# Attention scores of one gated block on Trainium2: 32x64 tiles become 64x64, and q is laid apart eightfold

## The chip, the cores and the metric

The kernel runs on one core of a Trainium2 chip, in one launch. The metric is the time of the execution on the device in microseconds (us). TensorE multiplies, ScalarE takes exponentials, VectorE and GpSimd do the elementwise work, and SyncE (SP) issues nearly all copies.

## The reference, cut to what matters

32 sequences of 128 rows and 128 features pass a gated cross attention with 16 heads of 8 features, then a gated feed-forward part of 512 hidden features whose output is turned into a count of spikes. All numbers are float32.

```python
qh = proj(layernorm(x), Wq, bq)        # 16 heads of 8
kh = proj(ctx, Wk, bk); vh = proj(ctx, Wv, bv)
z = einsum('bhqd,bhkd->bhqk', qh, kh) / sqrt(8)
z = where(tril(ones(T, T)), z, -inf)
attn = softmax(z, axis=-2)             # over the queries
x = x + tanh(g_xattn) * (einsum('bhqk,bhkd->bhqd', attn, vh) @ Wc.T + bc)
h = square(relu(layernorm(x) @ W_fc.T)) @ W_proj.T
x = x + tanh(g_ffn) * spikes(h) / 5    # 5 steps of a leaky threshold
```

## The kernel before

**Layout.** q and k are held transposed, features on the 128 partitions. A reordering of the weights puts a head's 8 features 4 partitions apart, so that 32 partitions hold 4 heads (SHARE = 4, GROUPS = 4). Since a product over 32 partitions would add the four heads up, q is "laid apart": `q_apart[:, ring, j, :]` has zeros except on the partitions of head j of each group of partitions. With it, one matmul over 32 partitions of k gives the scores of one head only.

**Units.** One sequence is two units p = 0, 1 of 8 heads each; `scores(u)` (L571) writes a unit into two of the four banks of `s_ps`, keys on the partitions and queries along the rows. First 4 bf16 matmuls add the causal mask from `tri` (L591), in tiles of 64 rows by 64 columns of the array, 256 columns of queries each. Then 8 fp32 matmuls (L600), each two passes and so 16 in the trace, add k times q in tiles of 32 rows by 64 columns. Four tiles at a time have array rows and columns of their own: two groups of 32 rows (b = 0, 1; different banks) by two groups of 64 columns (place = 0, 1). Keys of the lower half see all 128 queries (2 heads: 256 columns), those of the upper half only 64 (128 columns).

**What follows a unit.** VectorE takes the negated maxima over the queries (`maxes`, L860: L865 and L867). ScalarE takes 8 pairs of exponentials with their sums (`exps`, L352, in the trace an ACTIVATE and a read of the accumulator each). The unit u + 2 overwrites the bank of unit u: `scores` waits for `exp_done`.

**The loop.** TensorE's order in iteration s is written out by hand: scores(2s + 2), attend(s - 1) (L615, tiles of 128 rows by 32 columns), turn_x2 (L633, every second iteration), expand (L645, 128x128), scores(2s + 3), contract (L658), mix_heads (L624), and one of project_q, project_k, project_v (L559) and turn_x for a group of 4 sequences to come. ScalarE's order is exps(2s), exps(2s + 1), and from s = 4 on `rectify` (L360), the ReLU of what expand wrote.

**Where q is laid apart.** For sequences 0 and 1 VectorE does it, `q_here` (L959): SHARE operations over 128 columns each (L964), with the mask of head j in `head_scale`. For all others `q_of` writes `q_full` (L845), and SP copies it: `spread_q(g)` (L279), SHARE copies for a group of 4 sequences (L289), issued in iteration s = 4g - 3, wanted by the first unit of group g; spread_q(0) covers sequences 2 and 3. `q_apart` is a ring of two groups. Its zeros are written once, by VectorE (L930) and GpSimd (L449).

**The start.** VectorE's order: zeros (L930), `reorder` (L937), statistics (L820), q_here(0), stats_of(1), maxes(0), maxes(1), q_here(1), q_of(0), v_of(0), maxes(2). TensorE: fillers (L666), scores(0), scores(1), the projections of q and v, scores(2), project_k(1), project_v(1), turn_x(1), scores(3).

Of the kernel before, what the change touches and what calls it, by code (L numbers as in the profile page):

```python
# [11 lines left out]
B = 32  # L12
T = 128
# [11 lines left out]
HALF = T // 2  # L25
# [8 lines left out]
NG = B // G  # L34


ROWS = 32
SHARE = 4
GROUPS = H // SHARE
UNIT = 2  # L40
UNITS = B * GROUPS // UNIT
QRING = 2


# [6 lines left out]
def spike_levels():  # L51

    def spikes(y):
        mem, n = 0.0, 0
        for _ in range(STEPS):
            mem = BETA * mem + y - (THRESHOLD if mem > THRESHOLD else 0.0)
            n += mem > THRESHOLD
        return n  # L60

    levels = []
    for j in range(1, STEPS + 1):
        below, above = 0.0, 4.0 * THRESHOLD
        for _ in range(80):
            y = 0.5 * (below + above)
            below, above = (below, y) if spikes(y) >= j else (y, above)
        levels.append(below)
    return levels


def gated_block_kernel(nc, x, ctxT, w_qkv, vectors, w_late, out):
    with ExitStack() as ctx:
        def sb(name, shape, dt=F32):
            return ctx.enter_context(nc.sbuf_tensor(name, shape, dt))

        def pb(name, shape):
            return ctx.enter_context(nc.psum_tensor(name, shape, F32))
# [12 lines left out]
        bk_col, bq_col = bias_cols[:, 0:1], bias_cols[:, 1:2]  # L91
        head_scale = sb("head_scale", [D, SHARE])
        late_sb = sb("late_sb", [128, D + FF + FF])
# [33 lines left out]

        q_apart = sb("q_apart", [D, QRING, SHARE, PG * T])

# [25 lines left out]

        s_ps = pb("s_ps", [128, GROUPS, 512])
        a_ps = pb("a_ps", [128, 512])
        m_ps = pb("m_ps", [128, 512])  # L160
        f_ps = pb("f_ps", [128, 512])
# [86 lines left out]
        out_tok = out.rearrange("b t d -> t b d")  # L248
        SPREAD = 16 * SHARE
        LEVELS = spike_levels()  # L250
# [10 lines left out]
        def scores_of(p):  # L261
            return s_ps[:, p * UNIT:(p + 1) * UNIT, :]
# [7 lines left out]
        def _(sp):  # L270
# [8 lines left out]
            def spread_q(g):  # L279
# [7 lines left out]
                c = slice(0 if g else 2 * T, PG * T)  # L287
                for j in range(SHARE):
                    sp.dma_start(q_apart[j:D:SHARE, g % QRING, j, c], q_full[j:D:SHARE, g % 2, c])\  # L289
                        .then_inc(q_spread[g % 2], 16)  # L290
# [233 lines left out]
        def _(pe):  # L524
# [46 lines left out]
            def scores(u):  # L571

                s, p = u // 2, u % 2
                g, at = s // PG, (s % PG) * T
                if p == 0 and s == 0:
                    pe.wait_ge(q0_ready, 1)
                elif p == 0 and s == 1:
                    pe.wait_ge(q0_ready, 2)  # L580
                elif p == 0 and s == 2 or s % PG == 0 and p == 0:
                    pe.wait_ge(q_spread[g % 2], (g // 2 + 1) * SPREAD)
                if p == 0 and s % PG == 0:
                    pe.wait_ge(k_ready, g + 1)
                if u >= 2:
                    pe.wait_ge(exp_done, u - 1)
                for place in range(2):
                    for b in range(UNIT):
                        half = slice(b * HALF, (b + 1) * HALF)
                        diag = scores_of(p)[place * HALF:(place + 1) * HALF, b, :].rearrange("p (j q) -> p j q", q=T)  # L590
                        pe.matmul(diag[:, :, 0:HALF], ident_bf[half, half], tri[half, :], start=True, stop=False,  # L591
                                  skip_group_check=True)
                for high in range(2):
                    for b in range(UNIT):
                        rows = slice((b * UNIT + p) * ROWS, (b * UNIT + p + 1) * ROWS)
                        keys = k_all[rows, s * T + high * HALF:s * T + (high + 1) * HALF]
                        for place in range(2):
                            j = 1 - place if high else place
                            dst = scores_of(p)[place * HALF:(place + 1) * HALF, b, :].rearrange("p (j q) -> p j q", q=T)
                            m = pe.matmul(dst[:, 2:4, 0:HALF] if high else dst[:, 0:2, :], keys,  # L600
                                          q_apart[rows, g % QRING, j:SHARE:2, at + high * HALF:at + T],
                                          start=False, stop=True, skip_group_check=True)
                m.then_inc(scores_ready, 1)

# [83 lines left out]
            idle(s_ps[:, 2, :], 5)  # L688
            pe.wait_ge(mask_ready, 1)
            scores(0)  # L690
            pe.wait_ge(xn1_ready, 2)
            for i in range(1, PG):
                m = pe.transpose(m_ps[:, i * T:(i + 1) * T], xn1[:, i, :], ident[:])
            m.then_inc(xn1_turned, 1)
            pe.wait_ge(bias_ready, 1)
            scores(1)
            pe.wait_ge(xn1_t_ready, 2)
            pe.matmul(f_ps[:, T:], wq, xn1_t[:, T:], start=True, stop=True).then_inc(q_projected, 1)
            project_v(0)
            idle(n_ps[:], 2)  # L700
            for s in range(MAIN):
                fill(s)
                scores(2 * s + 2)
                if s >= 1:
                    attend(s - 1)
                if s == 0:
                    project_k(1)
                    project_v(1)
                    turn_x(1)
                if s == 1:  # L710
                    centre_wfc()
                if s >= 3 and s % 2 == 1:
                    turn_x2((s - 3) // 2)
                if s >= 4:
                    expand((s - 4) // 2, s % 2)
                fill(s)
                scores(2 * s + 3)
                if s >= 5:
                    contract((s - 5) // 2, (s - 5) % 2)
                if s >= 1:  # L720
                    mix_heads(s - 1)
                g = s // PG + 1
                if s % PG == 0 and g < NPG:
                    project_q(g)
                elif s % PG == 1 and 2 <= g < NPG:
                    project_k(g)
                elif s % PG == 2 and 2 <= g < NPG:
                    project_v(g)
                elif s % PG == 3 and g + 1 < NPG:
                    turn_x(g + 1)  # L730
# [418 lines left out]
```

## Time and profile before

| | us |
|---|---|
| median of 3 runs | 233.6 |
| lowest and highest run | 228.35, 234.63 |
| the profiled execution, its own time | 229.08 |
| its span | 227.1 |
| TensorE, ScalarE, VectorE, GpSimd busy | 211.8, 190.6, 182.5, 121.9 |
| exponentials of ScalarE (L352) | 165.7 |
| scores (L600) and masks (L591) on TensorE | 56.3, 19.4 |

The profile comes from one execution. Busy times are of the span of 227.1 us, and a busy TensorE is not one at its peak. The chain of waits is what ended last, followed back from the last instruction, at each step to what released it. "Idle before" is an engine's own pause ahead of a group, with what ended it.

### The profile page before, as it was taken

The numbers are of one execution on the slowest core, as the hardware profiler recorded it, in microseconds if no ns is written. First come the engines' busy times: TensorE is split into PE (matmuls) and PEld (weight loads), VectorE is DVE, ScalarE is ACT, GpSimd is POOL, SyncE is SP. The second block draws the span as 40 slices with busy tenths as digits, with TensorE's granted clock in tenths as the row PEclk, the third lists the DMA queues.
The fourth block names the chain that finished last, engine by engine and source line by source line (L and its number), as shares of the span: only waits on it lengthen the run. The fifth ranks groups of instructions, "written<-read, shape, count | busy, mean of one in ns | idle before, by whom it ended". The sixth has DMA issues, their size and how long they took to land.

```text
span 227.1 us, 8740 instructions
## 1 busy us (share of the span) xinstructions
PE 211.8 (93%) x3160; PEld 146.7 (65%) x3164; DVE 182.5 (80%) x546; ACT 190.6 (84%) x1069; POOL 121.9 (54%) x259
## 2 busy tenths in 40 slices
PE   7998989899999999999999999999999998889984
PEld 3455556567666676667667676667667676667873
DVE  5797967666879987988879987988888887767775
ACT  3198999989898989989898989999898989999620
POOL 4583382558434774658634764668544344545510
PEclk9999999999999999999999999999999999999999
DMA  5993100010001000010001000110001000000012
GB/s 160 313 325 135 46 4 3 1 49 0 3 6 47 26 26 4 23 49 9 21 3 48 25 26 4 27 46 22 6 4 52 25 25 3 26 0 27 0 26 69
DMA packets 8666, 9.73 MB, mean 43 GB/s; under 512 B 944, under 2 KB 6448, under 8 KB 8496
## 3 DMA queue, kind: packets, MB, share of 16 engines
q1 hardware_dynamic: 8480, 8.98, 12.4%
q8 instruction: 25, 0.41, 0.8%
q10 hardware_dynamic: 144, 0.20, 0.2%
q14 instruction: 17, 0.14, 0.2%
HBM read 5.11 MB, written 2.10 MB: 32 GB/s over the span
## 4 chain that ended last, share of the span: by engine, by line
PE 56%; ACT 29%; issue 6%; DVE 4%; DMA 3%; SPq 1%; DVEq 0%
ACT probs L352 28%; PE s_ps L600 14%; PE f_ps L645 12%; PE a_ps L615 10%; PE s_ps L591 5%; PE n_ps L658 3%; PE m_ps L559 3%; PE n_ps L633 2%; DMA q_apart<-q_full 2%; DMA ctx_all<-in_ctxT 1%; DVE count L919 1%; PE n_ps L742 1%; PE a_ps L624 1%; PE f_ps L545 1%; PE s_ps L666 1%
## 5 line engine op out<-in xcount | busy, mean ns | idle before, releaser
L352 ACT ACTIVATE probs<-s_ps,neg_max 128x128 f32<-128x128 f32 (+1 forms) x512 | 165.7, 386 | 1.5 <-DVE neg_max L867 1.3
L352 ACT ACTIVATION_READ_ACCUMULATOR probs<-s_ps,neg_max 128x1 f32 x512 | 129.1, 253 | 0.0
L865 DVE TENSOR_REDUCE neg_max<-s_ps 128x4 f32<-128x512 f32 x64 | 44.2, 691 | 26.6 <-PE s_ps L600 26.1
L600 PE MATMUL s_ps<-q_apart,k_all 32*64 32x256 f32 (+1 forms) x1024 | 56.3, 334 | 0.0
L476 POOL TENSOR_TENSOR inv_sum<-inv_row,head_here 128x32 f32<-128x32 f32 x32 | 7.7, 241 | 71.3 <-DVE inv_row L874 71.3
L600 PEld LDWEIGHTS s_ps<-q_apart,k_all 32*64 32x64 f32 x1024 | 32.6, 131 | 15.9
L645 PE MATMUL f_ps<-x_t,wfc_c 128*128 128x256 f32 x112 | 30.2, 392 | 0.0
L658 PE MATMUL n_ps<-late_sb,hidden 128*128 128x128 f32 x208 | 30.1, 288 | 0.0
L360 ACT ACTIVATE relu<-f_ps 128x512 f32<-128x512 f32 x28 | 16.8, 601 | 15.5 <-PE f_ps L645 15.5
L591 PEld LDWEIGHTS s_ps<-tri,ident_bf 64*64 64x64 bf16 x256 | 7.3, 103 | 34.4 <-ACT probs L352 25.1
L615 PE MATMUL a_ps<-probs,v_pad 128*32 128x64 f32 (+1 forms) x1024 | 27.8, 249 | 0.5 <-DVE x_all L883 0.5
L493 POOL TENSOR_TENSOR hidden<-relu 128x512 f32<-128x512 f32 x27 | 28.1, 1041 | 0.0
L658 PEld LDWEIGHTS n_ps<-late_sb,hidden 128*128 128x128 f32 x208 | 25.2, 191 | 4.5 <-issue 4.5
L591 PE MATMUL s_ps<-tri,ident_bf 64*64 64x256 bf16 x256 | 19.4, 293 | 8.4 <-ACT probs L352 7.0
L919 DVE SCALAR_TENSOR_TENSOR count<-current,count 128x256 f32<-128x256 f32 x52 | 26.6, 512 | 0.1
L867 DVE TENSOR_REDUCE neg_max<-s_ps 128x4 f32<-128x256 f32 x64 | 26.5, 414 | 0.0
L615 PEld LDWEIGHTS a_ps<-probs,v_pad 128*32 128x32 f32 x1024 | 22.6, 109 | 6.0 <-issue 5.8
L485 POOL TENSOR_TENSOR v_pad<-v_all,inv_sum 128x128 f32<-128x128 f32 x64 | 24.7, 408 | 2.5
L645 PEld LDWEIGHTS f_ps<-x_t,wfc_c 128*128 128x128 f32 x112 | 19.0, 190 | 2.7
L456 POOL TENSOR_TENSOR x_all<-x_all,vectors_sb 128x128 f32<-128x128 f32 x32 | 18.4, 575 | 1.8 <-DVE vectors_sb L985 1.8
L883 DVE SCALAR_TENSOR_TENSOR x_all<-a_ps,tanh_gates,x_all 128x128 f32<-128x128 f32 x32 | 11.2, 350 | 7.4 <-PE a_ps L624 7.4
L624 PE MATMUL a_ps<-late_sb,attn_t 128*128 128x128 f32 x64 | 12.9, 283 | 0.6 <-DVE attn_t L878 0.6
(139 smaller groups left out, 265.0 us busy)
## 6 DMA issues: line engine op xcount, KB each, us to landing
out<-x_all SPq DMA_DIRECT2D x15, 128.0 KB, 1.8
q_apart<-q_full SPq DMA_DIRECT2D x28, 64.0 KB, 1.9
ctx_all<-in_ctxT SPq DMA_DIRECT2D x1, 1536.0 KB, 15.4
late_sb<-in_w_late SPq DMA_DIRECT2D x1, 576.0 KB, 8.0
ctx_all<-in_ctxT SPq DMA_DIRECT2D x2, 256.0 KB, 5.1
x_all<-in_x SPq DMA_DIRECT2D x1, 256.0 KB, 6.9
qkv_sb<-in_w_qkv ACTq DMA_DIRECT2D x1, 193.0 KB, 2.9
x_all<-in_x SPq DMA_DIRECT2D x1, 192.0 KB, 4.3
```

Of the source, the lines that this page charges most:

```text
L352: e = act.activation(probs[s % 2][:, start:start + w], src, ACT.Exp, bias=neg_max[:, s % 2, c:c + 1], accum_out=row_sum[:, s % 2, c:c + 1])
L456: pool.tensor_tensor(seq(s), seq(s), bc_row, ALU.add).then_inc(bias_added, 1)
L485: m = pool.tensor_tensor(dst, v_all[:, s, :].rearrange("p (r a d) -> p r a d", a=2, d=ND), inv_sum[:, high, :, :].unsqueeze(3).to_broadcas ...
L493: pool.tensor_tensor(hidden[:, part, :], relu[:, part, :], relu[:, part, :], ALU.mult).then_inc(hidden_ready, 1)
L591: pe.matmul(diag[:, :, 0:HALF], ident_bf[half, half], tri[half, :], start=True, stop=False, skip_group_check=True)
L600: m = pe.matmul(dst[:, 2:4, 0:HALF] if high else dst[:, 0:2, :], keys, q_apart[rows, g % QRING, j:SHARE:2, at + high * HALF:at + T], start ...
L615: m = pe.matmul(o_ps[32 * tile:32 * tile + 32, high * HALF:], v_pad[s % 2][:, at:at + 32], probs[s % 2][:, start:start + w], start=(not hi ...
L645: m = pe.matmul(f_ps[:, i * G * T:(i + 1) * G * T], wfc_c[:, c * 128:(c + 1) * 128], x2_t[:, f % 2, :], start=True, stop=True)
L658: m = pe.matmul(spike_ps[:, i * D:(i + 1) * D], hidden[:, part, (n * G + i) * T:(n * G + i + 1) * T], wproj[:, part * 2 + n, :], start=(pa ...
L865: dve.tensor_reduce(of_unit[:, 0, :, p, :], blocks[:, :, 0:2, :], AX_X, ALU.max, negate=True)
L867: dve.tensor_reduce(of_unit[:, 1, :, p, :], blocks[:, :, 2:4, 0:HALF], AX_X, ALU.max, negate=True).then_inc(max_ready, 1)
L919: m = dve.scalar_tensor_tensor(out=count[:], in0=current[:], scalar=LEVELS[j], in1=count[:], op0=ALU.is_gt, op1=ALU.add)
```

## The change

A group of partitions now holds 8 heads on 64 partitions (SHARE = 8, so GROUPS = 2). The score matmuls take k and q_apart on 64 partitions (rows b * HALF on), and unit p picks the heads 4p to 4p + 3 of each half by the index j. Which heads a unit has, and where in `s_ps` they stand, stays the same; so do the number of matmuls and their columns. What grows with SHARE: q_apart has 8 planes instead of 4 (both memsets twice as long a row), q_here issues 8 operations, spread_q 8 copies of 16 partitions instead of 4 of 32, and head_scale has 8 columns. The semaphore counts of the copies (SPREAD) follow. `s_ps` keeps its four banks under another name for the number.

```diff
-ROWS = 32
-SHARE = 4
+SHARE = 8
 GROUPS = H // SHARE
 UNIT = 2
-UNITS = B * GROUPS // UNIT
...
-        s_ps = pb("s_ps", [128, GROUPS, 512])
+        s_ps = pb("s_ps", [128, 2 * UNIT, 512])
...
                 for high in range(2):
                     for b in range(UNIT):
-                        rows = slice((b * UNIT + p) * ROWS, (b * UNIT + p + 1) * ROWS)
+                        rows = slice(b * HALF, (b + 1) * HALF)
                         keys = k_all[rows, s * T + high * HALF:s * T + (high + 1) * HALF]
                         for place in range(2):
-                            j = 1 - place if high else place
+                            j = 4 * p + (1 - place if high else place)
                             dst = scores_of(p)[place * HALF:(place + 1) * HALF, b, :].rearrange("p (j q) -> p j q", q=T)
                             m = pe.matmul(dst[:, 2:4, 0:HALF] if high else dst[:, 0:2, :], keys,
-                                          q_apart[rows, g % QRING, j:SHARE:2, at + high * HALF:at + T],
+                                          q_apart[rows, g % QRING, j:4 * p + 4:2, at + high * HALF:at + T],
                                           start=False, stop=True, skip_group_check=True)
```

## Rows read from the trace of the kernel before

**Rows 1.** The page: busy time of the engines, and the granted clock by slices.
```profile
PE 211.8 (93%) x3160; PEld 146.7 (65%) x3164; DVE 182.5 (80%) x546; ACT 190.6 (84%) x1069; POOL 121.9 (54%) x259
...
PEclk9999999999999999999999999999999999999999
```
**Rows 2.** Chain of waits, 111 to 120 us: start us, us, what.
```profile
113.17 0.30 PE s_ps L591 x4
...
115.08 1.07 PE f_ps L645 x4
...
119.41 0.30 PE s_ps L591 x4
```
**Rows 3.** Costliest groups on the page: busy, mean ns | idle before, releaser.
```profile
L360 ACT ACTIVATE relu<-f_ps 128x512 f32<-128x512 f32 x28 | 16.8, 601 | 15.5 <-PE f_ps L645 15.5
```
**Rows 4.** Chain of waits, 150.5 to 158 us.
```profile
154.20 0.23 PE s_ps L591 x4
154.43 0.81 PE s_ps L600 x16
```
**Rows 5.** Chain of waits over the whole span: first and last L600 of the loop.
```profile
37.25 0.81 PE s_ps L600 x16
...
205.24 0.81 PE s_ps L600 x16
```
**Rows 6.** The same chain: L645 behind its own tile shape; bf16 ahead of fp32.
```profile
147.09 0.88 PE f_ps L645 x4
...
221.01 0.55 PE m_ps L772 x5
221.56 0.91 PE s_ps L765 x8
```
**Rows 7.** Weight loads, groups by line and shape: busy, mean ns | idle before.
```profile
L600 PEld LDWEIGHTS s_ps<-q_apart,k_all 32*64 32x64 f32 x1024 | 32.6, 131 | 15.9
...
L645 PEld LDWEIGHTS f_ps<-x_t,wfc_c 128*128 128x128 f32 x112 | 19.0, 190 | 2.7
```
**Rows 8.** Timeline of the start: start us, us, engine, line [idle before, releaser].
```profile
1.27 0.91 DVE L930 MEMSET q_apart<- 128x1024 f32 x1 [0.16 <-issue]
...
3.46 0.29 DVE L820 BATCH_NORM_STATS2 stats<-x_all 128x6 f32<-128x128 f32 x1 [0.80 <-DMA x_all<-in_x]
...
8.12 1.36 DVE L964 TENSOR_SCALAR q_apart<-n_ps,bias_cols,head_scale 128x128 f32<-128x128 f32 x4 [0.88 <-PE n_ps L687]
...
15.42 1.81 POOL L449 MEMSET q_apart<- 128x2048 f32 x1
...
19.00 0.46 POOL L456 TENSOR_TENSOR x_all<-x_all,vectors_sb 128x128 f32<-128x128 f32 x1 [1.77 <-DVE vectors_sb L985]
```
**Rows 9.** The chain of the whole span, its start.
```profile
15.00 0.53 SPq L289
...
16.85 4.43 DMA q_apart<-q_full
...
26.46 7.67 ACT probs L352 x47
```
**Rows 10.** The page's DMA issues: count, KB each, us to landing.
```profile
ctx_all<-in_ctxT SPq DMA_DIRECT2D x1, 1536.0 KB, 15.4
```
**Rows 11.** Line L289, the copies of spread_q: duration ns min/median/max, first and last start.
```profile
L289 SPq DMA_DIRECT2D q_apart<-q_full x32: 458/594/1723, 15.0 to 175.3; - x32
...
DMA to landing us min/median/max: 1.7/2.1/4.4
```
**Rows 12.** Timelines of VectorE, TensorE and SP around the copies.
```profile
23.64 0.74 DVE L845 TENSOR_SCALAR q_full<-m_ps,bias_cols 128x512 f32<-128x512 f32 x1
...
31.87 0.30 PE L591 MATMUL s_ps<-tri,ident_bf 64*64 64x256 bf16 x4 [0.49 <-ACT probs L352]
...
46.27 3.36 SPq L289 DMA_DIRECT2D q_apart<-q_full  x4
...
55.94 0.30 PE L591 MATMUL s_ps<-tri,ident_bf 64*64 64x256 bf16 x4
```

## The prediction

> **What bounds the kernel now.** I read the page first: TensorE is busy for 93% of the span, ScalarE for 84% [rows 1]. Such shares only say that two engines share the work, so the chain of waits comes next. In its steady part it alternates between them. One period runs from 113.17 to 119.41 us, 6.24 us: when ScalarE has freed a score buffer, TensorE writes the masks (L591), the scores (L600), the attention of the sequence before (L615) and one half of the feed-forward expansion (L645); its result releases ScalarE's rectification (L360), and only behind that, in ScalarE's order, come the exponentials whose end releases the next unit [rows 2]. So what TensorE saves between the release and L645's end shortens the period one for one, as long as ScalarE still idles before L360. It does so for 15.5 us in all, over 27 times [rows 3]. That is the cover for any saving there: about 0.55 us a period.
>
> In every fourth period, the one with project_v, the chain stays on TensorE through two units, the second of which starts at 154.20 with no wait before it [rows 4]. From 37.25 to 205.24 us there are 34 rows of L600 on the chain [rows 5]; the other units of this part lie beside ScalarE's work. 34 is therefore the multiplier of a saving per unit.
>
> **The change, part by part.**
>
> *The seam between masks and scores.* Both then use 64x64 tiles, where L600 now has 32x64. Neither count nor columns change: 4 mask matmuls and 16 passes of scores (8 matmuls, two passes each; half have 256 columns, half 128). What does the seam cost? Two readings. First, where the chain stays on TensorE, masks take 0.23 and scores 0.81 us, 1.04 together [rows 4]. The streaming in it: five bf16 passes of 256 columns take 0.55, so 0.11 for the masks if their four tiles run together; fp32 passes of 256 columns take 0.88/4 = 0.22 and of 128 columns 0.91/8 = 0.11, so 2 x 0.22 + 2 x 0.11 = 0.66 for the scores, four tiles together [rows 6]. That leaves 1.04 - 0.77 = 0.27 us for two times "first weights loaded with nothing to hide them, and the array run empty", 0.135 each. One of the two goes. Second, L645 takes 1.07 us behind the 128x32 tiles of L615 [rows 2] and 0.88 behind L633, which has its own tile shape [rows 6]: 0.19 for such a seam with 128 columns of weights. A load of 128 columns takes 190 ns against 131 for 64 [rows 7], so 0.06 less here: 0.13. I take 0.125. The change of type from bf16 to fp32 at this seam costs nothing by itself: 0.91 us for eight fp32 passes right behind five bf16 ones is eight times 0.11 [rows 6].
>
> 34 x 0.125 = 4.25 us saved. Bounds: nothing if the seam stays, 34 x 0.19 = 6.5 if it is worth what L645's is. The period falls to about 6.12 us, and ScalarE's idle time of 15.5 us covers all of it. The seam out of the scores into the next tile shape stays as it is, and VectorE's maxima are nowhere on the chain in this part.
>
> A rule bears on this. The row: masks and scores leave 0.27 us that is not streaming [rows 4, 6]. The Trainium skill ("TensorEngine Tiling (Array Packing)", Key Properties) says that a change of tiling mode drains the array while a change of tile does not; by that rule the seam goes, as by the rows. Another speaks against part of it: "TensorE: Matmul & The Clock Gate", Part 3, "What overlaps and what doesn't", lets a weight load overlap running matmuls only when the row group differs. The masks' tiles take all rows, so the scores' first load would stay exposed: the result of the second rival below. The trace disagrees: the scores have four rounds of loads on the same rows, and four exposed ones at 0.06 would not fit in 0.81 - 0.66 = 0.15.
>
> *q laid apart at the start.* q_here(0) and q_here(1) issue eight VectorE operations instead of four. Four take 1.36 us at 0.40 each, a pitch of 0.32 [rows 8], so each call grows by 4 x 0.32 = 1.3 us. Nothing hides it. The first ends at 10.8 instead of 9.48; TensorE's fillers end before 9.5 already, so unit 0, its maxima and the first exponentials come 1.2 us later (its seam gives 0.1 back). The second call waits behind maxes(1), so starts 1.1 later and ends 2.4 later. Behind it in VectorE's queue stand q_of(0), v_of(0) and maxes(2), and unit 2 and ScalarE's third group of exponentials wait for them: 2.4 us later too.
>
> *Copies.* q_of(0) releases spread_q(0): eight copies instead of four, of half the rows each. SP's first issue moves from 15.00 to 17.4. Issues follow at a pitch of (16.85 - 15.00)/3 = 0.62 us [rows 9], so the eighth starts at 17.4 + 7 x 0.62 = 21.7. The fourth landed 4.43 us after its issue at 16.85 [rows 9], while the load of 1.5 MB still ran (15.4 us to landing, from its issue at 5.2 until 20.6) [rows 10]; later ones land after 2.1 at the median [rows 11]. So 23.8 instead of 21.28, 2.5 us later, and unit 4 waits for it. That is longer than the 2.4 that ScalarE is late. Units 4 and 5 give 0.25 back, so the exponentials that start at 26.46 [rows 9] start 2.3 us later. From there to 37 us ScalarE runs without a pause and returns nothing. **Start: +2.3 us.**
>
> spread_q(1): q_full is ready at 24.38, then at 26.7; the eighth issue at 26.7 + 4.3 = 31.0, landed at 33.1; unit 8 wants it at 31.87 [rows 12], then 34.2. Hidden, with 1.1 us to spare. spread_q(2) to (7): first issue at 46.27, the eighth at 50.6, landed at 52.7; wanted at 55.94 [rows 12]. Hidden, though four copies take 3.36 us in that group where 2.4 is usual: one issue was 1 us longer, and two such would still fit. Behind these issues stand SP's stores, for which only the kernel's end waits, and the last spread_q is issued at 175.3 at the latest [rows 11], some 50 us before it.
>
> *Zeroing and weights.* VectorE's memset (0.91 us, L930) doubles; 0.80 us of idle time before the first statistics (L820) take all but 0.1 of it, and TensorE's L545 covers that rest [rows 8]. GpSimd's memset (1.81 us, L449) doubles; it waits 1.77 us for VectorE right behind it (L456) [rows 8], and VectorE is 2.3 us later itself. The reordering of weights and bias has the same sizes: nothing.
>
> **Sum** against the profiled execution of 229.1 us: 229.1 - 4.25 + 2.3 = 227.2, 0.8% less. The runs shown spread from 228.35 to 234.63 around a median of 233.6, and the profiled execution lies at their low end. On the median the same 1.9 us give 231.7. What a measurement of this kernel can tell from no change is about 2%.
>
> **The rivals.**
> - *The seam stays* (the chip does not treat the pair as one stream, or what I call a seam is a fixed cost of a new group). For it: no row shows two groups of small tiles of one shape in a row. Against: L645's 0.88 against 1.07. Then 229.1 + 2.3 = 231.4, +1.0%; on the median 235.9. Chance 0.15.
> - *Only the emptying is saved, the first weights stay exposed*: 0.065 a unit, 34 x 0.065 = 2.2; 229.1 - 2.2 + 2.3 = 229.2, no change. Chance 0.12.
> - *More is saved* than I see: 0.19 a unit with the start as reckoned gives 229.1 - 6.5 + 2.3 = 224.9, -1.8%; over 2% needs a cheaper start as well. Chance 0.08.
> - *Slower: the copies come late.* Place: spread_q(g) before the first unit of a group. If an issue of 16 rows took as long as the slowest seen, 1.72 us [rows 11], the eighth would start at 46.3 + 7 x 1.72 = 58.3, land at 60.4, and each of seven groups would lose 4.5 us, some 30 in all. It decides from a mean of (55.9 - 46.3 - 2.1)/7 = 1.07 us an issue; the median is 0.59. Chance 0.05.
> - *Slower: fp32 tiles of 64 rows don't run four together.* The scores' 0.66 would double: 34 x 0.66 = 22 us. Against: the masks' four tiles of this very shape need only 0.23 us [rows 4], and L615's tiles use all 128 rows. Chance 0.04.
>
> **How the numbers follow.** The forecast has 0.56. Its own range is -3.5 to 0 us around 229.1. The range asked for takes the first three rivals in: from 225 to 232 beside the profiled execution, 229.5 to 236.5 beside the median; as the new runs may fall anywhere in the spread of the old, 226 to 236.5. Faster by over 2% (4.6 us) needs the third rival and more: 0.07. Slower by over 2%: the last two and a start that costs twice what I say: 0.11. Within 2%: 0.82.
>
> **What would show it.** On the chain, masks 0.23 and scores 0.81 become 0.92 together, with scores starting about 0.11 to 0.16 us behind the masks; the period near 6.12 us; ScalarE's idle time before L360 down by some 3.5 us. At the start, two groups of eight VectorE operations of 2.6 us, eight SP issues, unit 4 at 23.8. Wrong if unit 4 starts before 23, if unit 8 waits for a copy, if TensorE's granted clock, at its upper level throughout by the page [rows 1], falls in the pause of 1.4 us before unit 0, or if the pair still takes 1.04.

## The result and the profile after

The changed kernel takes 226.31 us at the median of 7 runs (225.01 to 227.64), the kernel before 229.4 us at the median of 7 (227.88 to 234.63). The ratio is 0.9888, 95% interval 0.9853 to 0.9924: a gain of 1.1%, 2.6 us. The ratio compares only executions at the usual clock: the kernel before now and then takes over 232 us, in later runs always at a low mean granted clock (0.971 to 0.982), and with these executions its median is 3.1 us above the changed kernel's. Two of the three times shown ahead of the prediction were above 233 us; their clock is not on record. In three later sets of runs the kernel before had medians of 229.44, 229.11 and 229.68 us. The profiled executions, at mean clocks of 1.000 and 0.999, took 229.08 and 226.31 us, 2.8 apart.

The page of the changed kernel: busy time of the engines, then the costliest groups (busy, mean ns | idle before, releaser).

```profile
PE 201.3 (90%) x3164; PEld 143.2 (64%) x3164; DVE 188.6 (84%) x554; ACT 190.5 (85%) x1069; POOL 124.8 (56%) x259
...
L359 ACT ACTIVATE relu<-f_ps 128x512 f32<-128x512 f32 x28 | 16.8, 601 | 11.4 <-PE f_ps L644 11.4
```

TensorE is busy for 10.5 us less, but most of that lies beside ScalarE's work. What counts is ScalarE's idle time ahead of its rectification: 11.4 us where it was 15.5 [rows 1, 3].

The chain of waits in the same stretch, 111 to 120 us (start us, us, what):

```profile
113.20 0.30 PE s_ps L590 x4
113.50 0.65 PE s_ps L599 x16
...
114.95 1.07 PE f_ps L644 x4
...
119.28 0.30 PE s_ps L590 x4
```

The period is 6.08 us instead of 6.24 [rows 2]: the scores behind the masks take 0.65 instead of 0.81, all else in the chain is as before. And the chain in the period with project_v, 150 to 158 us:

```profile
153.11 0.23 PE s_ps L590 x4
153.34 0.65 PE s_ps L599 x16
...
155.30 1.08 PE m_ps L558 x32
156.38 0.08 issue
156.47 0.30 PE s_ps L590 x4
```

Masks and scores take 0.88 together instead of 1.04 [rows 4]. New is the piece "issue" ahead of 156.47: TensorE is through with L558 and waits. More on it below. That the pair has closed up shows in the weight loads (timeline of TensorE's loads, 53.9 to 54.2 us):

```profile
54.00 0.11 PEld L590 LDWEIGHTS s_ps<-tri,ident_bf 64*64 64x64 bf16 x4 [0.33 <-ACT probs L351]
54.02 0.25 PEld L599 LDWEIGHTS s_ps<-q_apart,k_all 64*64 64x64 f32 x8
```

The scores' first weights are loaded 0.02 us behind the masks' first load, while the masks' columns still stream. Before, they came behind the masks, 0.23 later (the same view of the kernel before, up to 56.2 us):

```profile
55.94 0.11 PEld L591 LDWEIGHTS s_ps<-tri,ident_bf 64*64 64x64 bf16 x4
56.17 0.15 PEld L600 LDWEIGHTS s_ps<-q_apart,k_all 32*64 32x64 f32 x4
```

The start, from the timelines of VectorE, GpSimd and TensorE:

```profile
1.49 1.76 DVE L929 MEMSET q_apart<- 128x2048 f32 x1 [0.38 <-issue]
...
7.83 2.64 DVE L963 TENSOR_SCALAR q_apart<-n_ps,bias_cols,head_scale 128x128 f32<-128x128 f32 x8
...
16.24 3.52 POOL L448 MEMSET q_apart<- 128x4096 f32 x1
20.76 0.46 POOL L455 TENSOR_TENSOR x_all<-x_all,vectors_sb 128x128 f32<-128x128 f32 x1 [1.01 <-DVE vectors_sb L984]
...
23.61 0.30 PE L590 MATMUL s_ps<-tri,ident_bf 64*64 64x256 bf16 x4 [1.15 <-DMA q_apart<-q_full]
```

and from the chain of the whole span:

```profile
16.95 0.57 SPq L288
...
21.83 1.74 DMA q_apart<-q_full
...
25.75 13.12 ACT probs L351 x79
```

Eight operations take 2.64 us instead of 1.36 [rows 8]; the first copy is issued at 16.95, the eighth at 21.83 instead of a fourth at 16.85 [rows 9]; unit 4 starts at 23.61 and waits for that copy; from 25.75 on ScalarE runs without a pause, as it did from 26.46.

Where the time went, unit by unit: the start of a unit's masks in both timelines, in us.

| unit | before | after | after - before |
|---|---|---|---|
| 0 | 9.59 | 10.56 | +0.97 |
| 2 | 14.66 | 16.58 | +1.92 |
| 4 | 21.33 | 23.61 | +2.28 |
| 10 | 36.95 | 38.92 | +1.97 |
| 34 | 113.17 | 113.20 | +0.03 |
| 63 | 204.94 | 202.56 | -2.38 |
| end of the span | 227.1 | 224.5 | -2.5 |

The changed kernel is two microseconds behind when the loop is in step, draws level at half of the span, and ends 2.5 ahead. Between the starts of units 10 and 63 it gains 4.36 us, by the unrounded times: 0.16 in each of the 26 periods and once more in unit 62, so 27 times 0.161. Unit 63 adds the last 0.15, between its start and the end of the span.

### The profile page after: what moved, and what is told of

It reads as the page before. It is cut to its first block, busy times and chain, and to the rows that moved or that the text cites. A ratio compares the mean times of both kernels' runs of the same rounds, so it can differ in the third digit from the quotient of the medians.

```text
span 224.5 us, 8784 instructions
## 1 busy us (share of the span) xinstructions
PE 201.3 (90%) x3164; PEld 143.2 (64%) x3164; DVE 188.6 (84%) x554; ACT 190.5 (85%) x1069; POOL 124.8 (56%) x259
## 4 chain that ended last, share of the span: by engine, by line
PE 54%; ACT 30%; issue 7%; DVE 5%; SPq 2%; DMA 1%; DVEq 0%; ACTq 0%
ACT probs L351 30%; PE f_ps L644 12%; PE s_ps L599 11%; PE a_ps L614 10%; PE s_ps L590 5%; PE n_ps L657 3%; PE m_ps L558 3%; PE n_ps L632 2%; SPq L288 2%; PE s_ps L665 2%; DVE count L918 1%; PE n_ps L741 1%; PE a_ps L623 1%; DVE q_apart L963 1%; PE s_ps L764 1%
## 5 line engine op out<-in xcount | busy, mean ns | idle before, releaser
L599 PE MATMUL s_ps<-q_apart,k_all 64*64 64x256 f32 (+1 forms) x1024 | 52.7, 322 | 0.0
L599 PEld LDWEIGHTS s_ps<-q_apart,k_all 64*64 64x64 f32 x1024 | 34.9, 133 | 8.9
L918 DVE SCALAR_TENSOR_TENSOR count<-current,count 128x256 f32<-128x256 f32 x52 | 28.8, 553 | 0.1
L359 ACT ACTIVATE relu<-f_ps 128x512 f32<-128x512 f32 x28 | 16.8, 601 | 11.4 <-PE f_ps L644 11.4
L441 POOL TENSOR_SCALAR xn<-x_all,neg_mean,rstd 128x128 f32<-128x128 f32 x28 | 13.3, 486 | 1.2 <-issue 1.0
```

The costliest lines, as they stand in the source:

```text
L918: m = dve.scalar_tensor_tensor(out=count[:], in0=current[:], scalar=LEVELS[j], in1=count[:], op0=ALU.is_gt, op1=ALU.add)
```

## The experiments

Theory 1, for the loop: the seam between masks and scores is a change of tile shape; it costs 0.155 us; only the unit that ScalarE releases passes it on. Rivals: it is the 64 rows that help, not the equal shapes; each unit on the chain counts. For the start: VectorE's operations and the copies carry the loss, against one of them alone.

**masks_32_rows**: equal shapes, at 32 rows; it leaves out the masks of half of the keys. In the kernel before:

```diff
-pe.matmul(diag[:, :, 0:HALF], ident_bf[half, half], tri[half, :], ...)
+some = slice((b * UNIT + p) * ROWS, (b * UNIT + p + 1) * ROWS)
+pe.matmul(diag[:, :, 0:HALF], ident_bf[some, half], tri[some, :], ...)
```

> The kernel before, in which the masks too are written in tiles of 32 rows by 64 columns, those of the unit's scores. Nothing is laid apart eightfold, so the start is that of before. It leaves out a part of the computation: each mask matmul has 32 rows instead of 64, so the masks of half of the keys are missing; count and columns of the matmuls stay. Theory 1 (the seam is a change of tile shape, whichever the shape): masks and scores take about 0.89 us together instead of 1.04, from unit 10 on 28 units pass it on at 0.155 each, and the start gains some 0.3; 229.1 - 4.4 - 0.3 = 224.4 us, 2% less. Theory 2 (the gain of the change is one of tiles with 64 rows, not of equal shapes): the pair stays at 1.04 and the time at 229.1.

Measured: 224.37 us at the median of 4 (223.72 to 224.81), ratio to before 0.9801, interval 0.9745 to 0.9858. Timeline of TensorE, 113 to 116 us (start us, us):

```profile
113.56 0.30 PE L592 MATMUL s_ps<-tri,ident_bf 32*64 32x256 bf16 x4
113.69 0.82 PE L601 MATMUL s_ps<-q_apart,k_all 32*64 32x256 f32 x16
114.44 1.16 PE L659 MATMUL n_ps<-late_sb,hidden 128*128 128x128 f32 x8
```

The pair takes 114.44 - 113.56 = 0.88 us, as much as with 64 rows on both sides. Theory 1 holds: with 64 columns, equal tiles of 32 rows close up as those of 64 do.

**wide_masks**: unequal shapes again, with 64 rows on both sides. In the changed kernel:

```diff
-for place in range(2):
-    for b in range(UNIT):
-        pe.matmul(diag[:, :, 0:HALF], ident_bf[half, half], tri[half, :], ...)   # diag: 64 partitions
+for b in range(UNIT):
+    pe.matmul(diag[:, :, 0:HALF], twice_bf[half, :], tri[half, :], ...)          # diag: all 128
...                                                          # GpSimd sets up twice_bf
```

> The changed kernel, with its masks in tiles of 64 rows by 128 columns: two mask matmuls of 256 columns instead of four, each for both places, from an identity that stands twice side by side; the scores stay at 64x64. Same result, same start but for three short GpSimd operations. Theory 1 (equal shapes): the rows are equal, the columns are not, and that is enough to bring the seam back: 28 units at 0.155, so 226.3 + 4.4 = 230.7 us, the pair at 1.04 or a little more, as the masks' first weights have 128 columns. Theory 2 (64 rows on both sides suffice): 226.3, the pair stays at 0.89.

Measured: 230.83 us (one execution). Timeline of TensorE, 113 to 116 us:

```profile
115.43 0.28 PE L598 MATMUL s_ps<-tri,twice_bf 64*128 64x256 bf16 x2 [0.50 <-ACT probs L353]
115.65 0.66 PE L614 MATMUL s_ps<-q_apart,k_all 64*64 64x256 f32 x8
```

The scores start 0.22 us behind the masks, not 0.13. The row groups are the same on both sides; other columns are enough to bring the seam back, though there are only two mask matmuls now.

**wide_masks_even** and **wide_masks_odd**: the same edit under `if p == 0` or `if p == 1`.

> As the wide masks, but only in the first unit of each sequence (p = 0). Theory 1 (what counts is one unit per period, the one that ScalarE releases and that ends at L644): 27 units at 0.155 = 4.2, so 230.5 us, nearly all of the wide masks' loss. Theory 2 (each row of the scores on the chain counts, 34, of which 7 are second units): 27 of 34 parts of the loss, with the rest in the other half.

> As the wide masks, but only in the second unit of each sequence (p = 1). Theory 1 (second units lie beside ScalarE's work, and where a group starts, TensorE waits 0.15 us for ScalarE after all): only the last unit's 0.155 shows and some tenths at the start; 226.3 + 0.3 = 226.6 us at most. Theory 2 (each row on the chain counts): 7 second units at 0.155 = 1.1, so 227.4 us.

Measured: 230.98 us (even), 227.47 (odd), one execution each. Timelines of TensorE between 152 and 156 us: even first,

```profile
153.66 0.28 PE L598 MATMUL s_ps<-tri,twice_bf 64*128 64x256 bf16 x2 [0.21 <-ACT probs L353]
153.88 0.88 PE L614 MATMUL s_ps<-q_apart,k_all 64*64 64x256 f32 x16
154.69 0.87 PE L629 MATMUL a_ps<-probs,v_pad 128*32 128x128 f32 x32
```

then odd:

```profile
154.06 0.28 PE L598 MATMUL s_ps<-tri,twice_bf 64*128 64x256 bf16 x2
154.28 0.88 PE L614 MATMUL s_ps<-q_apart,k_all 64*64 64x256 f32 x16
155.09 1.16 PE L672 MATMUL n_ps<-late_sb,hidden 128*128 128x128 f32 x8
```

In both the pair is at 1.03 us. From unit 10 to unit 63 the four kernels take (starts of the masks in the timelines):

| kernel | unit 10 | unit 63 | between |
|---|---|---|---|
| changed | 38.92 | 202.56 | 163.64 |
| wide masks, odd units | 39.95 | 203.58 | 163.63 |
| wide masks, even units | 39.71 | 207.21 | 167.50 |
| wide masks, all units | 39.44 | 206.94 | 167.50 |
| before | 36.95 | 204.94 | 167.99 |

This is the cleanest result of the study. Single executions can carry it, because this stretch repeats from kernel to kernel: the five traces with the seam of the kernel before (before and the four runs on parts of the start below) give 167.82 to 168.02 us, the four with the tiles of the changed one (changed, two_counts, laid_apart_by_three, changed_filled) 163.47 to 163.70. The seam in the second units costs nothing there, in the first units everything, although six second units of this stretch stand on the chain of waits [rows 4, 5]; the seventh is unit 63 itself. The odd kernel's 227.47 us is theory 2's number, but not by its cause: it was lost before unit 10, where the granted clock was 0.69 between 12 and 16 us (below).

**q_here_twice** and **eight_copies**: one part of the start each, in the kernel before.

```diff
 for j in range(SHARE):
     m = dve.tensor_scalar(q_apart[:, 0, j, ...], ps, bq_col, head_scale[:, j:j + 1], ...)
+for j in range(SHARE):                                      # into a tile that nothing reads
+    m = dve.tensor_scalar(q_spare[:, s, j, :], ps, bq_col, head_scale[:, j:j + 1], ...)
```

```diff
-sp.dma_start(q_apart[j:D:SHARE, ...], q_full[j:D:SHARE, ...])
+for first in (j, j + SHARE):
+    sp.dma_start(q_apart[first:D:2 * SHARE, ...], q_full[first:D:2 * SHARE, ...])
```

> The kernel before, whose q_here issues eight VectorE operations instead of four, the four new ones into a spare tile that nothing reads. Copies, zeros and tiles stay. It measures one part of the start alone. Theory 1 (VectorE's order carries the start): unit 2 comes 2.3 us later, unit 10 by about 2.2, since ScalarE runs without a pause behind it; 229.1 + 2.2 = 231.3 us. Theory 2 (the copies carry it, and VectorE's share is partly hidden): unit 4 waits for four copies until about 21.5 and for TensorE's own queue until about 23, so unit 10 is late by 1.5 or less; 230.6 us or less.

> The kernel before, whose spread_q issues eight copies of 16 rows instead of four of 32, to the same places; all else stays. It measures the copies alone. Theory 1 (eight issues follow at 0.62 us, the last starts at 19.3, while the large load still runs, and lands at about 21.6): unit 4 is 0.3 us late instead of 2.3, and the whole takes 229.4 us. Theory 2 (the number of copies itself is what costs in the start): the last lands 2.5 us later than now, unit 4 is 2 us late or more; 231 us.

Measured: 233.14 and 231.79 us, unit 10 at 41.20 and 39.60 instead of 36.95. Both losses are larger than either theory said. The timeline of TensorE in the run with eight VectorE operations shows something neither had:

```profile
9.90 0.30 PE L592 MATMUL s_ps<-tri,ident_bf 64*64 64x256 bf16 x4 [1.96 <-issue]
...
12.88 1.65 PE L699 MATMUL f_ps<-xn_t,wkq 128*128 128x384 f32 x2
```

L699's two passes take 1.65 us where they take 0.91 in the changed kernel (L697). The view by stretches (us, busy of PE, PEld, DVE, ACT, POOL, granted clock, DMA) has the reason:

```profile
8.00:12.00 4.00, 2.10 (x35) 1.35 (x39) 3.50 (x12) 0.47 (x2) 2.42 (x6) 1.00 1.04 335
12.00:16.00 4.00, 4.00 (x46) 2.43 (x40) 2.84 (x12) 3.97 (x26) 3.29 (x8) 0.50 1.08 339
16.00:20.00 4.00, 4.00 (x33) 1.81 (x30) 2.89 (x8) 1.41 (x10) 1.54 (x1) 0.50 0.62 252
```

TensorE paused for 1.96 us, and from 12 us on the granted clock is 0.50, the lower of its two levels, 1.2 GHz, though the engine is busy throughout. In the run with eight copies the same follows a pause of 2.02 us ahead of unit 4 (22.41), with 0.57 between 23 and 27 us. So both runs were repeated with that pause filled.

**q_here_twice_filled** and **eight_copies_filled**: six more fillers ahead of units 0 and 2, and ahead of unit 4.

```diff
-idle(s_ps[:, 2, :], 5)          # ahead of scores(0)
+idle(s_ps[:, 2, :], 11)
-idle(n_ps[:], 2)                # ahead of scores(2)
+idle(n_ps[:], 8)
```

```diff
+if s == 1:                      # ahead of scores(4)
+    pe.wait_ge(q_full_ready, 1)
+    idle(f_ps[:], 6)
...
```

> The kernel before with eight VectorE operations in q_here, and with six more filler matmuls (512 zero columns each, about 1.3 us) on TensorE ahead of unit 0 and six ahead of unit 2, where TensorE paused 1.96 us and less in the run without them. Theory 1 (the part of that run's loss beyond VectorE's was TensorE at half its clock from 12 to 22 us, and the pause ahead brought it down): the granted clock stays at its upper level after 9 us, unit 10 starts at about 38.2 to 38.6 instead of 41.20, and the whole takes some 230.5 us. Theory 2 (the loss is VectorE's order, the clock fell by the way): unit 10 at 40.5 or later, 232.5 us or more.

> The kernel before with eight copies of 16 rows, and with six more filler matmuls ahead of unit 4, where TensorE paused 2.0 us for the copies. Theory 1 (the fall of the clock at 23 us came of that pause and cost most): unit 4 still waits for the eighth copy, 1.1 us later than before, but unit 5 follows it after 2.9 us and not 4.5; unit 10 at about 38.0 instead of 39.60; 230.2 us. Theory 2 (the copies alone cost it): unit 10 at 39.2 or later, 231.5 us.

Measured: 230.71 and 229.85 us, one execution each; unit 10 at 38.92 and 37.70. The same stretch of the first:

```profile
12.00:16.00 4.00, 3.84 (x63) 2.54 (x61) 3.63 (x13) 3.37 (x19) 2.22 (x6) 1.00 0.95 261
```

The clock stays up, and at unit 10 2.3 and 1.9 us of the two losses are gone. That the fillers kept it up is likely, but not shown: each kernel ran once, and the clock differs between executions of one kernel too. What is left is the parts themselves: VectorE's operations make unit 10 late by 1.97 us, 0.3 to 0.7 more than expected here, the eight copies by 0.75. The chain of the first runs through the fillers ahead of units 0 and 2 (unit 0 starts at 10.98, VectorE is through at 10.72), so some tenth of its 1.97 is theirs. The copies' 0.75, against the 0.3 expected, have two causes on the chain (start us, us):

```profile
15.83 1.32 SPq L290
...
19.72 2.32 DMA q_apart<-q_full
22.03 0.04 issue
22.08 0.30 PE s_ps L592 x4
```

One issue took 1.32 us instead of 0.59, and the eighth landed 2.3 us after its own. How far single executions of one start can differ shows in the last run below: the changed kernel with fillers has unit 10 at 38.42, without them at 38.92. The figures for the parts of the start are good to some half of a microsecond.

**two_counts**: the changed kernel, whose first units wait for the copies of their own heads only.

```diff
-sp.dma_start(...).then_inc(q_spread[g % 2], 16)
+sp.dma_start(...).then_inc(q_spread[g % 2][j // 4], 16)
-elif p == 0 and s == 2 or s % PG == 0 and p == 0:
-    pe.wait_ge(q_spread[g % 2], (g // 2 + 1) * SPREAD)
+elif s == 2 or s % PG == 0 and s > 0:
+    pe.wait_ge(q_spread[g % 2][p], (g // 2 + 1) * SPREAD)    # SPREAD halved
```

> The changed kernel with two semaphore counts for its copies: heads 0 to 3 of each half are copied first and counted apart, and the first unit of a sequence waits for those alone. Theory 1 (with the VectorE part in place, only the copies' excess can be won): unit 4 starts at about 22.3 instead of 23.6, held by TensorE's own queue and by ScalarE, whose exponentials of unit 4 come 0.5 us sooner at best; 226.3 - 0.4 = 225.9 us. Theory 2 (the copies carry the start): 226.3 - 1.8 = 224.5 us.

Measured: 225.17 us (one execution). Unit 4 starts at 22.18, straight behind TensorE's own work (timeline, 22.1 to 22.4 us):

```profile
21.65 0.59 PE L538 MATMUL m_ps<-xn_t,wkq 128*128 128x512 f32 x1
22.18 0.30 PE L590 MATMUL s_ps<-tri,ident_bf 64*64 64x256 bf16 x4
```

Unit 10 starts at 37.78, 1.14 us before that of the changed kernel. Theory 1 had the start of unit 4 right but said 0.4 us, theory 2 1.8; the gain lies between. In the changed kernel ScalarE pauses for 0.72 us ahead of unit 4's exponentials, which start at 25.75; here they start at 24.67 without a pause. Of these 1.08 us, 0.2 came before the copies, as unit 0 is already 0.20 us earlier in this execution; about 0.9 is the copies'.

**laid_apart_by_three**: two counts, and q_here's second four operations elsewhere.

```diff
...
+act.wait_ge(q0_ready, 1)                                  # ScalarE, sequence 0, heads 4 to 7
+for j in range(4, SHARE):
+    m = act.activation(q_apart[:, 0, j, 0:T], n_ps[:, 0:T], ACT.Identity, bias=head_bias[:, j:j + 1],
+                       scale=head_scale[:, j:j + 1])
...
+pool.wait_ge(q_full_ready, 1)                             # GpSimd, sequence 1, heads 4 to 7
+for j in range(4, SHARE):
+    m = pool.tensor_scalar(q_apart[:, 0, j, T:2 * T], q_full[:, 0, T:2 * T], nothing[:],
+                           head_mask[:, j:j + 1], ALU.add, ALU.mult)
...
```

> The changed kernel, whose start is relieved: copies with two counts as above; of q_here's eight operations VectorE keeps four, ScalarE does heads 4 to 7 of sequence 0 before its first exponentials, where it idles for 3.6 us, and GpSimd those of sequence 1 out of q_full. Only the second unit of a sequence waits for these. Theory 1 (the start's 2.0 us are the work on VectorE and in the copies, and all of it can be taken beside other work): units 0 to 10 start as in the kernel before, and 229.1 - 28 x 0.16 - 0.3 = 224.3 us, 2% below before and 0.9% below the changed kernel. Theory 2 (GpSimd becomes late: its share ends at about 17.5, its memset of q_apart at 21, and the weighing of v behind it holds up attend): unit 5 and later are late by up to 1 us; 225.3 us.

Measured: 224.15 us at the median of 6 (224.05 to 226.57), ratio to before 0.9798, interval 0.9738 to 0.9858. Its timeline at the start:

```profile
8.35 1.50 ACT L342 ACTIVATE q_apart<-n_ps,head_bias,head_scale 128x128 f32<-128x128 f32 x4 [1.56 <-DVE q_apart L988]
...
14.72 1.74 POOL L464 TENSOR_SCALAR q_apart<-q_full,nothing,head_mask 128x128 f32<-128x128 f32 x4
16.39 3.52 POOL L467 MEMSET q_apart<- 128x4096 f32 x1
20.08 0.45 POOL L474 TENSOR_TENSOR x_all<-x_all,vectors_sb 128x128 f32<-128x128 f32 x1 [0.17 <-DVE vectors_sb L1009]
```

and its chain of waits from 12 us on:

```profile
23.42 13.10 ACT probs L363 x79
```

Unit 10 starts at 36.56, 0.39 us before that of the kernel before: the whole loss of the start is gone, and the seams of the first units show. GpSimd is just in time (a pause of 0.17 us behind its memset), so the theory that it would be late falls. This version is faster than the kernel before by 2.0%, and its median is about 1% below that of the changed one, which ran in another set.

**changed_filled**: the changed kernel with the fillers ahead of units 0, 2 and 4.

> The changed kernel with the fillers of both runs above, ahead of units 0, 2 and 4, and nothing else changed. Theory 1 (the changed kernel's longer pauses at the start now and then bring TensorE's clock down, which is why two of its seven runs took 227.5 us at a mean granted clock of 0.992 and five 226.2 at 0.998 to 1.000): all runs at 0.998 or above, 226.2 us, none above 226.8. Theory 2 (fillers delay the units behind them): 226.8 us or more throughout.

Measured: 226.22 us at the median of 4, from 225.59 to 227.89. The median is as theory 1 said, the upper end is not: the run of 227.89 us has a mean granted clock of 0.999, and theory 1 had none above 226.8. So the fall of the clock does not explain all of the changed kernel's spread, and what else does stays open.

## Why the prediction was right or wrong

**The number, 231.7 us, was wrong, by its anchor.** The step that failed is "On the median the same 1.9 us give 231.7". The sum itself was made against the profiled execution and gave 227.2; measured there were 226.31. The median of the three runs, 233.6, was 4.2 us above the 229.4 of seven, and carrying the sum over to it moved the forecast above the time of the kernel before. The lesson lies in the sentence ahead of it: the profiled execution at the low end, with the clock at its upper level throughout, was the better anchor. Against it the forecast was 0.8% less, and measured were 1.2% between the profiled executions and 1.1% by the ratio. That the sum comes so near is partly luck: two of its factors were off in opposite directions, as the paragraph on the count says.

**The seam.** The mechanism was right: equal shapes, no seam, no cost of the change from bf16 to fp32, four tiles at a time as before. The price was mis-sized: 0.125 predicted, 0.16 measured (1.04 to 0.88). Of the two readings, the halving of 0.27 gave 0.135 and L645's 0.13. Both took the saving for one load and one emptying of equal size at either seam. In the timelines the scores' start moved up by 0.10 (from 0.23 behind the masks to 0.13) and their own time fell by 0.06.

The Trainium skill ("TensorE: Matmul & The Clock Gate", Part 3, "What overlaps and what doesn't") lets a weight load overlap running matmuls only when the row group differs. The trace disagrees: the scores' loads start 0.02 us behind the masks' on the same rows, while the masks' matmuls run. The Trainium skill ("TensorEngine Tiling (Array Packing)", Key Properties) also says that a change of tiling mode drains the array. The runs agree by their times: shapes equal at 64x64 and at 32x64, 0.88 us; rows equal but columns not, 1.03. No trace shows the draining itself.

**The count, 34, was wrong, and made up for the price.** 34 x 0.125 = 4.25 was predicted; 27 x 0.161 = 4.36 is what happened between the starts of units 10 and 63, and unit 63, the last, gave 0.15 more. The step that failed is "34 is therefore the multiplier of a saving per unit"; 28 passed it on. The product was right by luck, the count too high by a fifth and the price too low by as much. Six of the seven second units on the chain passed nothing on. In the period with project_v TensorE ended its work just when ScalarE's release came too: unit 48 starts 0.31 us behind the start of the next exponentials before the change (157.25, 157.56) and 0.30 behind it after (156.17, 156.47). The chain names one of two that came together. The seam saved in unit 47 became TensorE's pause ahead of 156.47. The odd and even wide masks show it: 163.63 against 167.50. What was left out was to ask, at each place where the chain stays on TensorE, when ScalarE's release would have come.

**The cover.** Right: ScalarE's idle time ahead of L360 fell by 4.1 us (3.5 predicted), the period to 6.08 (6.12), and 11.4 us are left.

**The start.** +2.3 us predicted, +1.97 measured at unit 10; gross, without the seams of the first units, 2.36 (from laid_apart_by_three) against some 2.55. Its steps held: pitch 0.32 of L964, eight issues, unit 4 at 23.6 (23.8), unit 8 without a wait for a copy, ScalarE without a pause from 25.75 to unit 10, both memsets hidden. Mis-sized was the first: unit 0 came 0.97 us late and not 1.2 to 1.3, since TensorE's work ahead of it ran faster in this execution (L544's two passes 1.76 us, 2.04 before; q's projection, L686, 0.46, 0.77 before), with the same columns and, by the profile, the same clock; why stays open. TensorE's fillers ended at 8.22 and not at 9.39, so its pause ahead of unit 0 was 2.35 us and not 1.4. The eighth issue came at 21.83 where 21.7 was forecast, by two errors that cancel: the first came at 16.95 and not at 17.4, and one of the eight took 1.05 us. The prediction also had ScalarE 2.4 us late by VectorE alone, so that the copies added 0.1; the runs give them more. With the copies' excess away 1.14 us come back at unit 10, with VectorE's too another 1.22.

**The rivals.** That the seam stays, or half of it: no. That 0.19 a unit is saved: no, 0.16. That the copies come late: no group waited; the eighth copy of the first full group landed at 32.77, and unit 8 started at 33.85. That 64-row tiles don't run together: no, 0.88 us. The clock was named as a thing that would prove the forecast wrong; it stayed up in the profiled execution, but fell in three of the experiments (q_here_twice, eight_copies, wide_masks_odd), so it deserved a rival with a price of its own, by the first two 1.9 to 2.3 us.

## What to carry to other kernels

Two neighbouring groups of small matmuls should have the same tile shape, rows and columns both (seen here for 32x64, 64x64 and 64x128); if one has to be bent to the other, bend the one whose operands are cheaper to lay out. Here bending the masks to the scores' shape of 32x64 closed the seam as well, with no cost at the start, but with part of the masks left out; a version that has them all was not tried. A row on the chain of waits counts towards the multiplier only where the other releaser would have come earlier by at least the saving, so look at every such place for what would have released it otherwise. And a doubling of many small operations is paid for where an engine has no idle time, in the start: split them by who needs them first, and hand the rest to engines that wait.

## What the runs showed of the hardware

TensorE's granted clock fell to 0.50 in the start of three executions: after pauses of 1.96 us (q_here_twice), 2.02 us (eight_copies) and 1.81 us (wide_masks_odd). In the first it stayed there from 12 to about 22 us with the engine busy. Repeated with six filler matmuls in each pause, the first two kept 1.00, and unit 10 came 2.3 and 1.9 us sooner. But pauses of 1.81 us in two_counts and wide_masks and of 2.35 us in the changed kernel brought nothing down in their profiled executions, and the kernel before has executions at a mean of 0.971 to 0.982, of which no trace is kept. So the pause alone doesn't decide, and its part in the falls is not shown.

Issues of copies come at 0.59 us whether they have 16 or 32 rows, but in about half of the groups one takes longer: 1.05 us in the first group of the changed kernel, 1.32 and 1.38 in that of two others, 1.72 at most [rows 11]. And two shapes need not differ in rows for the seam to be there: 64x128 next to 64x64 costs 0.14 us (167.50 - 163.63, over 27 first units), nearly the 0.16 of 64x64 next to 32x64.
